# Two of eight context chunks as float16 parts, the context copy on ScalarE, spare PSUM places at the start

### What is the reference?

```python
feats  = spectral_features(x)                       # (16, 1024, 64)
h      = gelu(layernorm(feats @ W1 + b1)) @ W2 + b2  # hidden width 128
xn     = layernorm(h)
scores = einsum('bnd,bmd->bnm', xn, xn) / sqrt(64)
h      = h + einsum('bnm,bmd->bnd', softmax(scores), xn)     # the context
yn     = layernorm(h)
z      = relu(yn @ Wi.T + bi)
for l in range(2):                                   # expert by route_id, plus a shared one
    z  = relu(shared_l(z) + expert_l(z) + z)
h      = h + z @ Wo.T + bo
```

### What was edited?

Chunks 4 and 5 of batches 1 to 14 no longer go to TensorE in float32. ScalarE writes the high float16 part of `probs` for each of them. The low part of chunk 4 is made by GpSimd, that of chunk 5 by VectorE. TensorE then takes three pairs of float16 products in place of one pair in float32. The parts of xn are kept for two batches (`hl` doubled), and the last four chunks are taken in the order 6, 7, 4, 5.

The copy of `ps_o` moves from VectorE to ScalarE, between the first two and the next two exponentials. In the first stage the blocks of batches 0 to 2 get PSUM places of their own and are made one after the other ahead of the projections; the six matmuls that only kept TensorE busy there are gone. On SyncE the transposing transfer of yn now comes ahead of the selection of wide weight rows for batch 14. Batch 12 ends like those before it, through a transposing transfer, and no longer through TensorE.

```diff
+SPLIT_CHUNKS = (4, 5)
+FIRST_SPLIT = 1
...
-        hl = sb("hl", [P, NT, 2 * D], F16)
+        hl = sb("hl", [P, 2, NT, 2 * D], F16)
...
+        def hidden_place(b):
+            if b < 2 * EXPANDED:
+                return (ps_s[:, 0, :], ps_s[:, 1, :], ps_bc[:, :], ps_s[:, 0, :])[b]
+            return ps_s[:, b % 2, :]
...
+        def in_parts(i, c):
+            return c in SPLIT_CHUNKS and not (isinstance(i, int) and (i < FIRST_SPLIT or i == B1))
...
# SyncE
+                if has(-1):
+                    turned_y(i - 1)
                 if isinstance(i, int) and i == B2:
                     select_wide(1, B2)
-                if has(-1):
-                    turned_y(i - 1)
             pipeline(sp, turn, *MAIN_LOOP)
+            turned_out(B - 4)
...
# GpSimd
+            def probs_low(i, n):
+                wait(pool, s_p_hi[n], i - FIRST_SPLIT + 1)
+                pool.tensor_tensor(probs_part[:, n, 1, :], probs[:, SPLIT_CHUNKS[n], :], probs_part[:, n, 0, :], ALU.subtract)\
+                    .then_inc(s_p_lo[n], 1)
...
                 if has(-1):
                     rstd(1, n2, i - 1)
+                if has(0) and in_parts(i, SPLIT_CHUNKS[0]):
+                    probs_low(i, 0)
+                if has(-1):
                     low_y(i - 1)
...
# TensorE
+                if u == 0:
+                    hidden_expanded(0, (0, 1))
+                    pe.wait_ge(s_gw_rows, 2)
+                    hidden_expanded(1, (0,))
                 if u == 1:
-                    project(1, 0)
+                    wait(pe, s_gelu, 1)
+                    hidden_expanded(1, (1,))
...
+            LATE = (6, 7) + SPLIT_CHUNKS
...
+            def context_in_parts(i, q, c, last):
+                place = SPLIT_CHUNKS.index(c)
+                wait(pe, s_p_lo[place], i - FIRST_SPLIT + 1)
+                for n, (x_part, p_part) in enumerate(((0, 0), (1, 0), (0, 1))):
+                    for f in range(2):
+                        m = pe.matmul(ps_o[f * D:(f + 1) * D, :], hl[:, q, c, x_part * D:(x_part + 1) * D],
+                                      probs_part[:, place, p_part, f * HALF:(f + 1) * HALF],
+                                      start=False, stop=(last and n == 2))
+                m.then_inc(s_pv, 1)
...
-                if isinstance(i, int) and i == B1:
-                    y_transposes(B - 4, ps_c)
...
# ScalarE
+            def ctx_out(b):
+                wait(act, s_pv, 8 * (b + 1))
+                wait(act, s_ctxt, b)
+                act.activation(ctx_t[:, :], ps_o[:, :], ACT.Identity).then_inc(s_ctx, 1)
+            def probs_high(i, n):
+                c = SPLIT_CHUNKS[n]
+                wait(act, s_exp, 8 * i + c + 1)
+                act.activation(probs_part[:, n, 0, :], probs[:, c, :], ACT.Identity).then_inc(s_p_hi[n], 1)
...
                     exps(i, q, 0)
-                if has(2) and not begun:
-                    square(n1, xsq, i + 2)
+                if has(-1):
+                    ctx_out(i - 1)
                 if has(-2):
                     inner_relus(i - 2)
                 if has(0):
                     exps(i, q, 1)
+                if has(2) and not begun:
+                    square(n1, xsq, i + 2)
...
                     exps(i, q, 2)
+                if has(0) and in_parts(i, SPLIT_CHUNKS[0]):
+                    probs_high(i, 0)
                 if has(-3):
                     add_bo(i - 3, ps_c[:, :])
                 if has(0):
                     exps(i, q, 3)
+                if has(0) and in_parts(i, SPLIT_CHUNKS[1]):
+                    probs_high(i, 1)
...
# VectorE
-                if has(-1):
-                    ctx_out(i - 1)
...
-                if has(-4):
-                    result_turned(i - 4, q)
                 if has(2) and not begun:
                     squares(0, n1, i + 2, xsq)
+                if has(-4):
+                    result_turned(i - 4, q)
...
+                if has(0) and in_parts(i, SPLIT_CHUNKS[1]):
+                    probs_low(i, 1)
```

More of the change, by code:

```diff
@@ L22 @@
+import itertools
 import math
@@ L96, in tower @@
         h3_end = at("h3_end", [P, T], F32, 24 * T)
+        probs_part = at("probs_part", [P, 2, 2, T], F16, 24 * T)
         rows_x = at("rows_x", [P, EXPANDED, PARTS * 2, NG, P], F16, 8 * T)
@@ L197, in tower @@
         ps_a = ctx.enter_context(nc.psum_tensor("ps_a", [P, HALF], F32))
-        ps_b = ctx.enter_context(nc.psum_tensor("ps_b", [P, HALF], F32))
-        ps_c = ctx.enter_context(nc.psum_tensor("ps_c", [P, HALF], F32))
+        ps_bc = ctx.enter_context(nc.psum_tensor("ps_bc", [P, T], F32))
+        ps_b, ps_c = ps_bc[:, 0:HALF], ps_bc[:, HALF:T]
         hid = (ps_o, ps_a)
@@ L244, in tower @@
         s_pv = sem("s_pv")
+        s_p_hi = [sem(f"s_p_hi{n}") for n in range(2)]
+        s_p_lo = [sem(f"s_p_lo{n}") for n in range(2)]
         s_ctx = sem("s_ctx")
@@ L400, in turned @@
                 sp.dma_start_transpose(hi_lo[:, q, :].rearrange("p (k t) -> p k t", t=P),
-                                       hl[:, :, :].rearrange("p k d -> p (k d)")).then_inc(s_hilo[q], 16)
+                                       hl[:, q, :, :].rearrange("p k d -> p (k d)")).then_inc(s_hilo[q], 16)
             def swap(b, q):
@@ L535, in low_x @@
             def low_x(b, q):
-                low(n1, xn[:, q, :], hl[:, :, 0:D], hl[:, :, D:2 * D], b)
+                low(n1, xn[:, q, :], hl[:, q, :, 0:D], hl[:, q, :, D:2 * D], b)
             def low_y(b):
@@ L576, in _ @@
             pipeline(pool, turn, *MAIN_LOOP)
+            add_low(B - 4)
             wait(pool, n2["cen"], B)
@@ L642, in h_transposes, with hidden_expanded @@
                 m.then_inc(s_htt, 1)
-            def hidden_expanded(u):
-                wait(pe, s_gelu, 2 * u)
+            def hidden_expanded(u, batches):
                 pe.wait_ge(s_expand, NG * (u + 1))
@@ L650, in hidden_expanded @@
                 for t, (w_part, x_part, v) in enumerate(terms):
-                    for quad in range(QUADS):
-                        e, f = quad // 2, quad % 2
-                        m = pe.matmul(ps_s[:, e, f * HALF:(f + 1) * HALF], w_rows[rows(quad), w_part, v, :],
+                    for e, f in itertools.product(batches, range(2)):
+                        quad = 2 * e + f
+                        m = pe.matmul(hidden_place(2 * u + e)[:, f * HALF:(f + 1) * HALF], w_rows[rows(quad), w_part, v, :],
                                       rows_x[rows(quad), u, 2 * x_part + v, :, :].rearrange("p j f -> p (j f)"),
@@ L659, in mlp_step @@
             def mlp_step(u):
+                if u == 0:
+                    hidden_expanded(0, (0, 1))
+                    pe.wait_ge(s_gw_rows, 2)
+                    hidden_expanded(1, (0,))
                 if u == 1:
-                    project(1, 0)
+                    wait(pe, s_gelu, 1)
+                    hidden_expanded(1, (1,))
                 if u == EXPANDED:
-                    pe.wait_ge(s_gw_rows, 2)
                     pe.wait_ge(s_rows, 32)
                     pe.wait_ge(s_rows_pool, 32)
-                if u < EXPANDED:
-                    hidden_expanded(u)
-                elif u < STEPS:
+                if EXPANDED <= u < STEPS:
                     wait(pe, s_gelu, 2 * u)
@@ L677, in mlp_step @@
                         m.then_inc(s_hid, 1)
-                if u == 0:
-                    keep_awake(4, ps_c[:, :])
                 if u >= 2:
                     for e in range(2):
-                        if u > 2 or e == 1:
-                            h_transposes(u, e)
+                        h_transposes(u, e)
                 if u == STEPS:
@@ L689, in mlp_step @@
                     for e in range(2):
[L690 to L694, removed]
+                        project(u, e)
             for u in range(STEPS + 1):
                 mlp_step(u)
+            LATE = (6, 7) + SPLIT_CHUNKS
             def context(i, q, chunks):
@@ L704, in context @@
                         wait(pe, s_ctx, i)
+                    last = c == (NT - 1 if isinstance(i, int) and i == 0 else LATE[-1])
+                    if in_parts(i, c):
+                        context_in_parts(i, q, c, last)
+                        continue
                     wait(pe, s_exp, 8 * i + c + 1)
@@ L707, in context @@
                         m = pe.matmul(ps_o[f * D:(f + 1) * D, :], xn[:, q, c * D:(c + 1) * D],
-                                      probs[:, c, f * HALF:(f + 1) * HALF], start=(c == 0), stop=(c == NT - 1))
+                                      probs[:, c, f * HALF:(f + 1) * HALF], start=(c == 0), stop=last)
                     m.then_inc(s_pv, 1)
+            def context_in_parts(i, q, c, last):
[7 more added lines that the diff above has]
+                m.then_inc(s_pv, 1)
             def ctx_transposes(b):
+                if isinstance(b, int) and b == 0:
+                    pe.wait_ge(s_h, B)
                 wait(pe, s_ctx, b + 1)
```

(45 more changed lines are left out.)

### Where does the old version spend its time?

How to read it: one execution, slowest core, us unless ns; L and a number is a source line. 1 busy time by engine, 2 the same in 40 slices (tenths; PEclk the granted TensorE clock), 3 DMA queues, 4 the chain that set the end, 5 groups by cost and what they waited for, 6 DMA issues and landing times.

```text
span 337.8 us, 7329 instructions
## 1 busy us (share of the span) xinstructions
PE 329.6 (98%) x2136; PEld 137.7 (41%) x2136; DVE 266.3 (79%) x471; ACT 254.5 (75%) x496; POOL 155.2 (46%) x163
## 2 busy tenths in 40 slices
PE   6999999999999999999999999999999999999995
PEld 2333432333444344444434344444343434343553
DVE  6989898776777888888888887978788887846553
ACT  1579876677877878787979788787878787777772
POOL 6303320364554556555664647273736374614210
PEclk9999999999999999999999999999999999999999
DMA  4600420235335436353535344445443444534403
GB/s 106 227 17 1 82 45 2 40 84 95 96 65 125 96 83 135 81 116 86 124 93 115 87 112 106 109 93 125 93 112 87 114 100 119 123 108 111 99 0 93
DMA packets 76490, 31.29 MB, mean 93 GB/s; under 512 B 65766, under 2 KB 74216, under 8 KB 76344
## 3 DMA queue, kind: packets, MB, share of 16 engines
q1 hardware_dynamic: 74420, 28.36, 36.2%
q0 software_dynamic: 320, 2.38, 2.0%
q10 hardware_dynamic: 1732, 0.33, 0.4%
HBM read 2.68 MB, written 4.46 MB: 21 GB/s over the span
## 4 chain that ended last, share of the span: by engine, by line
PE 89%; DVE 3%; issue 2%; ACT 2%; SPq 2%; DMA 1%; DVEq 0%; ACTq 0%
PE ps_o L707 32%; PE ps_s L623 25%; PE ps_a L735 3%; PE ps_c L770 3%; PE ps_c L715 3%; PE ps_c L587 2%; PE ps_a L753 2%; PE ps_a L756 2%; PE ps_b L756 2%; PE ps_b L753 2%; PE ps_b L754 2%; PE ps_a L754 2%; PE ps_o L632 2%; PE ps_a L632 1%; ACT probs L947 1%
## 5 line engine op out<-in xcount | busy, mean ns | idle before, releaser
L967 ACT ACTIVATE probs<-ps_s 128x1024 f32<-128x1024 f32 x128 | 130.4, 1035 | 10.8 <-PE ps_s L623 8.3
L707 PE MATMUL ps_o<-probs,xn 128*64 128x512 f32 x512 | 118.0, 599 | 0.0
L623 PE MATMUL ps_s<-lo_hi,hi_lo 64*128 64x512 f16 x256 | 76.7, 378 | 0.0
L623 PE MATMUL ps_s<-hi_lo,lo_hi 64*128 64x512 f16 x256 | 75.8, 378 | 0.0
L527 POOL TENSOR_TENSOR lnstat<-lnstat,minus_half 128x8 f32<-128x8 f32 x31 | 60.6, 1956 | 2.4
L707 PEld LDWEIGHTS ps_o<-probs,xn 128*64 128x64 f32 x512 | 33.5, 136 | 66.7 <-issue 59.5
L1289 DVE SCALAR_TENSOR_TENSOR h_lo<-h,h_hi 128x512 f16<-128x512 f32 x56 | 48.4, 864 | 5.8
L533 POOL TENSOR_TENSOR hl<-xn,hl 128x512 f16<-128x512 f32 x16 | 18.5, 1158 | 67.1 <-DVE hl L1265 67.1
L623 PE MATMUL ps_s<-hi_lo 64*128 64x512 f16 x128 | 48.1, 376 | 0.0
L623 PE MATMUL ps_s<-lo_hi 64*128 64x512 f16 x128 | 48.1, 376 | 0.0
L1284 DVE TENSOR_SCALAR h_hi<-h 128x512 f16<-128x512 f32 x56 | 29.9, 534 | 15.8 <-ACT h L990 15.8
(11 more groups left out here) (213 smaller groups left out, 592.6 us busy)
## 6 DMA issues: line engine op xcount, KB each, us to landing
wsel<-table SPq DMA_DIRECT2D x56, 129.0 KB, 2.0
lo_hi<-hi_lo SPq DMA_DIRECT2D x32, 128.0 KB, 2.3
out_h<-y_out SPq DMA_DIRECT2D x15, 256.0 KB, 2.6
stage<-in_experts POOLq DMA_DIRECT2D x1, 2064.0 KB, 7.8
wide<-stage SPq DMA_DIRECT2D x8, 129.0 KB, 2.0
hi_lo<-hl SPq DMA_TRANSPOSE x16, 3.1
yn_t<-hl SPq DMA_TRANSPOSE x15, 3.1
y_turned<-y_part SPq DMA_TRANSPOSE x12, 3.1
```

Source lines behind the costliest of these rows:

```text
L623: m = pe.matmul(ps_s[:, c % 2, f * HALF:(f + 1) * HALF], keys[f][:, c * P:(c + 1) * P], queries[f][:, f * HALF:(f + 1) * HALF], start=(n = ...
L707: m = pe.matmul(ps_o[f * D:(f + 1) * D, :], xn[:, q, c * D:(c + 1) * D], probs[:, c, f * HALF:(f + 1) * HALF], start=(c == 0), stop=(c == ...
L967: act.activation(probs[:, c, :], ps_s[:, c % 2, :], ACT.Exp, scale=float(D) ** -0.5, accum_out=denom[:, q, c:c + 1]).then_inc(s_exp, 1)
```

### How long did it take before?

| | before |
|---|---|
| time, median of 3 runs | 340.6 us (340.39 to 340.77) |
| profiled execution, its own time | 340.0 us |
| its span in the profile | 337.8 us |
| PE busy | 329.6 us (98%) |
| DVE busy | 266.3 us (79%) |
| ACT busy | 254.5 us (75%) |
| POOL busy | 155.2 us (46%) |
| chain that ended last, PE's share | 89% |
| of it the context, line 707 | 32% |
| of it the scores, line 623 | 25% |

### What was predicted before the run?

TensorE was taken to set the pace, with ScalarE nearly full too. From 340.6 us, 4.9 for 14 turns and 1 for the ends were subtracted, giving 334.7 us, with 331.0 to 339.5 in 8 of 10 cases.

### Did it help?

Slower: a run takes 6.1% more time than it did.

The changed kernel takes 361.08 us (median of 6 runs, 359.86 to 363.02) against 340.55 us before (6 runs): 1.0608 times as long, with a 95% interval of 1.0578 to 1.0638. The forecast was 334.7 us. The profiled execution took 362.8 us by its own time, 1.7 us above the median, and its span is 360.8 us.

What follows compares the result with a forecast made beforehand.

Steps and rivals of the forecast that it cites:

- The step that failed: GpSimd, busy 28.69 of 50 us: its low part comes ahead of yn's and pushes yn's transfer back into existing slack; no size.
- The second half of that step: VectorE per turn: it gives up the context copy, gets one low part, and stays near 15.5 us.
- the rival that was named: ScalarE keeps waits of 1.4 us or more, sets a 17.9 us turn; about 343.6 us in all; slower given 0.12.
- Its price: ScalarE per turn: context copy 0.68 and two high parts of about 1.0 each add 2.7 us to 13.8, making 16.5.
- The gain: TensorE's split chunks: 0.65 to 0.70 us against 0.895, 5.5 to 7 us over 28 chunks; 4.9 us kept over 14 turns.
- The ends: Earlier first blocks, transposes leaving TensorE in turn 15, and a transfer no longer behind the wide rows: about 1 us gained.

### Why was the prediction wrong?

**The main cause.** The low part of chunk 4, 2.13 us of GpSimd per turn, was put into a chain from engine to engine that had hardly any slack. With chunk 4 alone in parts the kernel took 355.8 us; with chunk 5 alone, whose low part VectorE makes, 342.6 us; with neither, 341.5 us. So chunk 4's parts cost 14.2 us by themselves and 18.5 us beside chunk 5's (361.1 - 342.6), of 19.5 us for the whole split; ScalarE has the same high part to make for either chunk, so it is the low part made by GpSimd, where it stands in GpSimd's order, that costs.

**The step that failed.** The prediction let GpSimd's low part push yn's transfer back "into what slack there was". It had GpSimd busy for 28.69 of 50 us, and it gave that slack no length and the push no price. The room wasn't where the instruction went. Before the change GpSimd already waited 1.1 to 1.7 us in a steady turn for the transfer of y, in the order transfer of y, its addition, root, low part of yn; and the next transfer of y is issued by SyncE behind yn's transfer and four selections of weight rows. That closes a loop of one turn, which ran at TensorE's 17.7 us. The timeline of the kernel before (start us, us, engine, line, operation; in brackets the idle time before it and what ended it):

```profile
199.85 1.35 POOL L559 TENSOR_TENSOR h_all<-h_all,y_turned 128x512 f16 x1 [1.74 <-DMA y_turned<-y_part]
...
201.63 2.16 POOL L527 TENSOR_TENSOR lnstat<-lnstat,minus_half 128x8 f32<-128x8 f32 x1
...
205.21 1.16 POOL L533 TENSOR_TENSOR hl<-yn,hl 128x512 f16<-128x512 f32 x1 [1.43 <-DVE hl L1272]
...
206.47 1.25 SPq L414 DMA_TRANSPOSE yn_t<-hl  x1
...
209.27 4.39 SPq L430 DMA_DIRECT2D wsel<-table  x4
213.79 1.26 SPq L422 DMA_TRANSPOSE y_turned<-y_part  x1
...
217.03 1.16 POOL L559 TENSOR_TENSOR h_all<-h_all,y_turned 128x512 f16 x1 [1.15 <-DMA y_turned<-y_part]
...
219.49 0.23 POOL L524 TENSOR_TENSOR lnstat<-lnstat,eps_sb 128x8 f32<-128x8 f32 x1 [1.31 <-DVE lnstat L1253]
```

In this part of the loop GpSimd waits for something from outside it only in the last row, 1.31 us for a sum that VectorE makes for yn, and that in every second turn: a slack of some 0.65 us per turn. Between the end of the root (line 527) and yn's low part (533) lay 1.43 us; in the changed kernel, with the low part of chunk 4 between them, it is 3.28 us. The 1.85 us more, less the slack, make 1.2 us per turn by this estimate, and the turn grew by 1.13, from 17.71 to 18.84 us. TensorE, full before, idles for 4.2 of 50 us. That SyncE's part of the loop counts was shown by issuing the transfer of y behind one selection and not four: the kernel took 351.5 us, against 361.1.

**The second half of that step.** The prediction counted VectorE's and GpSimd's work each by itself. While GpSimd made the low part, the instruction of VectorE that met it stood still for most of that time: yn's scaling took 2.44 us and not 0.69; where GpSimd's low part was moved behind yn's, it met VectorE's own low part, which took 3.02 us and not 1.22, and the kernel still took 354.7 us. So the cost goes with GpSimd's instruction to both places tried, and no single wait explains all of it.

**Not the rival that was named.** The prediction feared that ScalarE would be full. Its price was right: 0.60 us for the copy of the context and about 1.07 for each high part make 2.7 us per turn, as forecast. But in the changed kernel it was busy for 42.99 of 50 us, while with chunk 5 alone in parts it had a larger share, 45.09 of 50, and TensorE was full. With the same two high parts, and the transfer of y issued behind one selection, ScalarE was busy for 46.29 of 50 us in a kernel 9.6 us faster. That ScalarE would not be the next limit is not shown: where GpSimd's low part was moved behind yn's, its exponentials and a high part were in the chain that ended last.

**The gain was real, and small.** A float16 chunk took 0.65 us on TensorE beside 0.9 in float32, as forecast, and with chunk 5 alone in parts a turn fell from the 17.62 us of no chunk in parts to 17.44.

**The ends.** About 1 us was expected from the two ends together. The start gave it: TensorE turned the first context at 60.2 us and not at 61.2. The other end went the other way. The prediction took it for a gain that yn's transfer no longer queued behind the wide rows, and didn't ask what would queue behind them instead: the transfer of y, and so the next yn, for which TensorE waited 4.97 us. With SyncE's old order there alone put back the kernel took 355.6 us, 5.4 less. With no chunk in parts TensorE waited 2.06 us at the same place, so this loss doesn't come from the split alone.

**What stays open.** Adding chunk 5's parts to chunk 4's costs 5.3 us more (355.8 to 361.1), although chunk 5 alone costs 1.0. In the traces the same loop turns in 18.84 and not 18.42 us. GpSimd's addition of y's low part, which is in the loop, takes 1.32 to 1.69 us with both chunks and 1.16 to 1.17 with chunk 4 alone (150 to 250 us); no run tested it by itself. Nor was a kernel run in which VectorE makes both low parts, or GpSimd that of chunk 5, so GpSimd's slowness and the place of its instruction are not told apart in full.

### What carries over to other kernels?

An engine that is half idle may still have no room at the place where an instruction is put: follow the loop from that place through its neighbours in program order, the transfers and the queue that issues them, back to itself, and compare its length with the turn. Put work on GpSimd only after looking at which instructions of VectorE will run beside it, since they may stand still for as long as it takes, as yn's scaling did here. And when a transfer is moved ahead of others in a queue, ask what now waits behind those others.

### What did the runs show that was not expected?

For the low part of the same 128x1024 block GpSimd takes 2.13 us and VectorE 1.22, so handing it over costs 0.9 us of engine time even before VectorE stands still. The Trainium skill's "GPSIMD Engine Reference", section "8. Key points", calls VectorE about twice as fast for elementwise work; here the measured ratio is 1.75.

TensorE's clock fell behind some of its long waits, and not behind others. In the changed kernel it waited 4.97 us for yn, and the float16 matmuls of 512 columns right behind that wait took 0.60 to 0.63 us and started 0.40 to 0.43 us apart; a turn earlier they took 0.38 and started 0.21 to 0.23 apart. That is the lower of its two levels, 1.2 and not 2.4 GHz: the granted clock was 0.50 of full from 338 to 340 us. With the selection of wide rows put back ahead of yn's transfer TensorE was busy throughout from 320 to 340 us and the clock was 1.00; a wait of 3.12 us shortly before, up to 316.18 us, had not lowered it. Yet in an early turn a wait of 2.33 us was followed by the lower level in the changed kernel (0.51 from 91 to 94 us), and a wait of 2.31 us at that place by full clock with the wide rows ahead. So the length of the wait doesn't tell by itself. The changed kernel's own times go with the clock: the two executions at a mean granted clock of 0.993 and 0.994 took 359.9 us, the three at 0.985 and 0.986 took 361.7 to 363.0.
